# Early-fusion block with 64 experts: weight loads in two transfers each, three under way, requested in a written order

## The diff under test

Every load is made in two transfers of one half each (q = 0, 1), and SyncE waits ahead of each transfer for the third before it (in attention for the second before it). The transfers take turns on four semaphores. A load's landing is announced on one semaphore, `landed`, by SyncE, in the order of a written list of all loads, when SyncE gets to a later transfer; the products wait on its count. Beside the products the loads follow `BESIDE_UP`, where before they followed the loop: w1 8, 9, 7, 10, 11, w2 7, 8, w1 12, 13, w2 9, 10, w1 14, 15, w2 11 to 15.

```diff
@@ attention_phase, sync
-                    load_w1(sp, weights, j, 1)
+                    load_w1(sp, weights, j, IN_ATTENTION)
...
-                    load_w2(sp, weights, j, 1)
+                    load_w2(sp, weights, j, IN_ATTENTION)
@@ up_bias
-                for j in halves_in(i):
-                    pe.wait_ge(weights.w1_in[j % RING1], 16 * (j // RING1 + 1))
+                pe.wait_ge(weights.landed, in_order(1, halves_in(i)))
@@ down
-                for j in halves_in(i):
-                    pe.wait_ge(weights.w2_in[j % RING2], 16 * (j // RING2 + 1))
+                pe.wait_ge(weights.landed, in_order(2, halves_in(i)))
@@ dispatch_expert_phase, sync
-            for i in range(NPAIR):
-
-                sp.wait_ge(h_filled, i + 1)
-                for j in halves_in(i):
-                    if j + RING1 < HALVES:
-                        load_w1(sp, weights, j + RING1)
-
-                if i == 0:
+            for k, j in BESIDE_UP:
+                if k == 2:
+                    sp.wait_ge(y_filled, (j - RING2) // 2 + 1)
+                    load_w2(sp, weights, j)
+                elif j == RING1 - 1:
                     sp.wait_ge(v_filled, VN)
                     sp.wait_ge(shifted, B * ST)
-                    load_w1(sp, weights, RING1 - 1)
-
-                if i >= 1:
-                    sp.wait_ge(y_filled, i)
-                    for j in halves_in(i - 1):
-                        if j + RING2 < HALVES:
-                            load_w2(sp, weights, j + RING2)
+                    load_w1(sp, weights, j)
+                else:
+                    sp.wait_ge(h_filled, (j - RING1) // 2 + 1)
+                    load_w1(sp, weights, j)
+            last_landed(sp, weights)
@@ Weights
-        self.nc, self.landings = nc, []
-        self.w1_in = [a.sem(f"w1_in{j}") for j in range(RING1)]
-        self.w2_in = [a.sem(f"w2_in{j}") for j in range(RING2)]
+        self.nc, self.started = nc, 0
+        self.part_in = [a.sem(f"part_in{q}") for q in range(2 * PARTS)]
+        self.landed = a.sem("landed")
@@ the helpers
-UNDER_WAY = 2
...
+PARTS, UNDER_WAY, IN_ATTENTION = 2, 3, 2
+FIRST_LOADS = [(1, 0), (1, 1), (2, 0), (2, 1), (1, 2), (1, 3), (2, 2), (2, 3)]
+IN_DISPATCH = [(k, j) for j in range(EARLY, EARLY + 3) for k in (1, 2)]
+BESIDE_UP = [(1, 8), (1, 9), (1, 7), (1, 10), (2, 7), (2, 8), (1, 11), (2, 9), (1, 12), (1, 13), (2, 10), (2, 11),
+             (1, 14), (1, 15), (2, 12), (2, 13), (2, 14), (2, 15)]
+LOADS = FIRST_LOADS + IN_DISPATCH + BESIDE_UP
+
+
+def in_order(k, js):
+
+    return max(LOADS.index((k, j)) for j in js) + 1
+
+
+def load(eng, w, k, j, under_way):
+
+    assert LOADS[w.started // PARTS] == (k, j)
+    dst, src = (w.w1s[j % RING1], w.w1[j]) if k == 1 else (w.w2s[j % RING2], w.w2[j])
+    for q in range(PARTS):
+        behind_landed(eng, w)
+        part_landed(eng, w, w.started - under_way)
+        eng.dma_start(dst[:, q, :], src[:, q, :]).then_inc(w.part_in[w.started % (2 * PARTS)], 16)
+        w.started += 1
+
+
+def part_landed(eng, w, n):
+
+    if n >= 0:
+        eng.wait_ge(w.part_in[n % (2 * PARTS)], 16 * (n // (2 * PARTS) + 1))
+
+
+def behind_landed(eng, w):
+
+    n = w.started - UNDER_WAY
+    part_landed(eng, w, n)
+    if n >= 0 and n % PARTS == PARTS - 1:
+        eng.sem_inc(w.landed, 1)
+
+
+def last_landed(eng, w):
+
+    for _ in range(UNDER_WAY):
+        behind_landed(eng, w)
+        w.started += 1
```

More of the change, by code:

```diff
@@ L1981, in select_group @@
                            ident2[:, n:n + PAIR_E - 1:2].unsqueeze(2).to_broadcast([P, GE, EC]))
-UNDER_WAY = 2
[L1987 to L1991, removed]
+PARTS, UNDER_WAY, IN_ATTENTION = 2, 3, 2
[26 more added lines that the diff above has]
+        w.started += 1
 def load_w1(eng, w, j, under_way=UNDER_WAY):
-    behind_landed(eng, w, w.w1_in[j % RING1], 16 * (j // RING1 + 1), under_way)
-    eng.dma_start(w.w1s[j % RING1], w.w1[j]).then_inc(w.w1_in[j % RING1], 16)
+    load(eng, w, 1, j, under_way)
 def load_w2(eng, w, j, under_way=UNDER_WAY):
-    behind_landed(eng, w, w.w2_in[j % RING2], 16 * (j // RING2 + 1), under_way)
-    eng.dma_start(w.w2s[j % RING2], w.w2[j]).then_inc(w.w2_in[j % RING2], 16)
+    load(eng, w, 2, j, under_way)
 def fusion_kernel(nc, i, out):
```

## The computation

```
h = patch_embedding(x)                    # 16x16 patches, real part of an FFT, projection to D = 192
h = concatenate([h, txt], axis=1)         # 325 tokens a batch
h = h + attention(layernorm(h))           # 12 heads, rotary, causal
# soft mixture of n = 64 experts with p = 16 slots each
phi_n = phi * rsqrt(sum(phi**2, 0) + EPS_NORM)
logits = einsum('bmd,npd->bmnp', x, phi_n)
D = softmax(logits, axis=1)               # dispatch
C = softmax(logits.reshape(b, m, n*p))    # combine
Xs = einsum('bmd,bmnp->bnpd', x, D)
hdn = layernorm(Xs, ln_g, ln_b)
hdn = gelu(einsum('bnpd,ndh->bnph', hdn, w1) + b1)      # 192 -> 384
Ys = einsum('bnph,nhd->bnpd', hdn, w2) + b2             # 384 -> 192
h = h + einsum('bsd,bms->bmd', Ys.reshape(b, n*p, d), C)
```

## Where the time went without the edit

| | |
|---|---|
| time, median of 3 (lowest to highest) | 286.23 us (284.5 to 286.93) |
| the profiled execution: time; span of its slowest core (core 4) | 285.29 us; 283.8 us |
| spans of all cores | 280.0, 279.5, 279.3, 279.4, 283.8, 277.2, 279.7, 278.0 us |
| granted TensorE clock, core by core | 0.986, 0.994, 0.994, 0.994, 0.977, 0.991, 0.979, 0.993 |
| busy on core 4: PE, PEld, DVE, ACT, POOL | 89%, 68%, 47%, 36%, 18% |
| 200 to 210 us on core 4: PE busy, granted clock, DMA share, GB/s | 8.41 of 10 us, 0.83, 0.96, 327 |
| 230 to 240 us on core 4 | 6.75 of 10 us, 1.00, 0.94, 317 |
| weight loads, from issue to landing, by destination | 6.5 to 7.7 us (medians), 1152 KB each |

### One profiled run, no edit

The page is one execution under the profiler, slowest core; times in us unless marked ns, Lnnn a source line. Parts: engine busy times, 40 slices in busy tenths (PEclk is TensorE's granted clock), DMA queues, the critical chain, the costliest instruction groups (busy, mean ns, idle before and its releaser), DMA issues.

```text
span 283.8 us, 7098 instructions; the slowest of 8 cores (277.2 to 283.8 us)
## 1 busy us (share of the span) xinstructions
PE 252.3 (89%) x2692; PEld 191.7 (68%) x2695; DVE 133.8 (47%) x345; ACT 102.1 (36%) x224; POOL 52.1 (18%) x95
## 2 busy tenths in 40 slices
PE   7998989999989888899899899989787995979963
PEld 3678967867657677556896698975554771736762
DVE  6437426677586674225583448775220120112133
ACT  2303067641665615653346665552010110111100
POOL 7101110000017661000240001145130320200000
PEclk9999999999999999999999999999799999879998
DMA  6592012000445404545000444368999899999102
GB/s 131 91 183 88 1 33 53 0 0 2 164 173 175 161 0 143 192 169 167 2 0 0 168 168 161 121 236 270 341 291 328 295 322 320 304 286 359 51 2 72
DMA packets 14226, 42.75 MB, mean 151 GB/s; under 512 B 1301, under 2 KB 5930, under 8 KB 14194
## 3 DMA queue, kind: packets, MB, share of 16 engines
q1 hardware_dynamic: 13564, 41.90, 46.7%
q10 hardware_dynamic: 630, 0.40, 0.7%
HBM read 41.80 MB, written 0.50 MB: 149 GB/s over the span
## 4 chain that ended last, share of the span: by engine, by line
PE 40%; issue 5%; DVE 4%; ACT 1%; DVEq 0%; ACTq 0%
PE di_sbank L1567 7%; PE di_mbank L1517 6%; PE di_sbank L1483 6%; PE di_vbank L1583 4%; PE di_sbank L1548 3%; PE di_sbank L530 3%; PE di_sbank L1469 2%; PE di_sbank L1974 2%; DVE all_lg L1856 1%; PE di_sbank L1517 1%; PE di_vbank L1496 1%; PE di_mbank L1974 1%; PE di_mbank L1501 1%; PE di_sbank L1501 1%; PE di_sbank L1431 1%
## 5 line engine op out<-in xcount | busy, mean ns | idle before, releaser
L1102 DVE TENSOR_REDUCE at_mx<-at_vbank 128x1 f32<-128x326 f32 (+2 forms) x44 | 22.3, 555 | 8.5 <-PE at_vbank L722 8.4
L1860 DVE COPY_PREDICATED ys<-all_second,di_sbank 128x192 f32<-128x192 int32 x16 | 5.1, 372 | 36.4 <-ACT ys L1722 36.4
L1856 DVE COPY all_lg<-di_sbank 128x384 f32<-128x384 f32 x16 | 8.9, 557 | 26.9 <-PE di_sbank L1548 26.9
L1583 PE MATMUL di_vbank<-ys,e2s 128*128 128x193 f32 (+1 forms) x96 | 18.9, 336 | 2.7 <-DVE ys L1860 2.7
L1722 ACT COPY ys<-di_sbank 128x192 f32<-128x192 f32 x16 | 4.3, 323 | 46.9 <-PE di_sbank L1567 46.9
L1567 PE MATMUL di_sbank<-wt_w_slot,all_lg 64*32 64x192 f32 x480 | 15.5, 352 | 5.0 <-issue 4.2
L1583 PEld LDWEIGHTS di_vbank<-ys,e2s 128*128 128x128 f32 (+1 forms) x96 | 15.3, 183 | 3.7 <-issue 3.2
L958 ACT CAST at_qT<-at_sbank 128x384 fp32r<-128x384 f32 x24 | 10.5, 493 | 17.1 <-PE at_sbank L685 17.1
L1567 PEld LDWEIGHTS di_sbank<-wt_w_slot,all_lg 64*32 64x32 f32 x480 | 11.3, 113 | 6.7 <-issue 5.9
L1714 ACT ACTIVATE hid<-di_mbank 128x384 f32<-128x384 f32 x8 | 3.9, 490 | 27.7 <-PE di_sbank L1517 27.7
L1548 PEld LDWEIGHTS di_sbank<-all_ident,hid 128*128 128x128 f32 x48 | 7.9, 228 | 8.1 <-issue 8.0
(11 more groups left out here) (303 smaller groups left out, 629.5 us busy)
## 6 DMA issues: line engine op xcount, KB each, us to landing
wt_w_slot<-in_L_ffn_w_dram SPq DMA_DIRECT2D x18, 1152.0 KB, 6.9
late<-in_L_ffn_w_dram SPq DMA_DIRECT2D x6, 1152.0 KB, 7.0
after_phi<-in_L_ffn_w_dram SPq DMA_DIRECT2D x4, 1152.0 KB, 7.7
all_lg<-in_L_ffn_w_dram SPq DMA_DIRECT2D x2, 1152.0 KB, 6.5
w1last<-in_L_ffn_w_dram SPq DMA_DIRECT2D x2, 1152.0 KB, 7.4
pt_img<-in_x_dram SPq DMA_DIRECT2D x6, 196.0 KB, 6.3
phi_in<-in_L_ffn_phi_dram SPq DMA_DIRECT2D x1, 768.0 KB, 8.1
pt_pw_a<-in_L_tok_proj_w_dram SPq DMA_DIRECT2D x1, 216.0 KB, 2.5
```

The source lines that it names most:

```text
L1102: dve.tensor_reduce(mx[u][:, t, h0:h0 + 2 * n - 1:2], o[:, 0:n * keys].rearrange("p (n k) -> p n k", n=n), AX.X, ALU.max).then_inc(v_freed, 1)
L1583: mm = pe.matmul(cbank[t][0:r, b * (D + 1):(b + 1) * (D + 1)], e2s[b][:, i, t * P:t * P + r], ys[:, b, i % YS, :], start=(i == 0 and b == ...
L1856: dve.tensor_copy(hT[:, DT * half:DT * half + DT, :], tbank[:, 0:HID].rearrange("p (t c) -> p t c", t=DT)).then_inc(t_read, 1)
```

## Measured

The edit cost 0.66% of the run time.

The changed kernel took 286.38 us (median of 20 runs, 284.48 to 288.11) against 285.64 us for the kernel before (median of 20 runs, 281.58 to 289.62). The ratio is 1.0066, 95% interval 1.0042 to 1.009: slower by about 1.9 us. (It compares the fast runs alone, so it is not the ratio of the two medians.) In the profiled execution core 4 is again the slowest, at 286.5 us, and the spans of the eight cores run from 277.5 to 286.5 us.

What follows compares the result with a forecast made beforehand. It took TensorE and the weight-load stream as running close together, with instruction-fetch gaps on the slowest core; 2 us from gaps and about 0.5 from the clock gave 286.2 - 2.5 = 283.7 us, between 279.8 and 287.6.

Steps and rivals of the forecast that it cites:

- the stream keeps its length: Weight loads beside the expert products: the change moves no fewer bytes, so the load stream was to stay as long as before.
- strongest counter-case: Beside the products: stream 5% slower, roughly 70 us become 73.5, last product waits on every core, gaps stay; about 289.5 us.
- each announcement comes before its product is due: Landings, announced only when a later load is requested, were still to be announced in the list before their products are due.
- Two readings: Core 5: its last load lands as the last product starts, 12 us before the end; its 277.2 us limits the gain.
- the stated limit of some 4 us: Gain capped at some 4 us, because core 5, at 277.2 us, is already at the end of the load stream.
- late instruction fetches behind the weight stream: Slowest core, inside runs of products: three gaps of 2.09, 3.09 and 2.13 us, read as instruction fetches delayed by weight loads.
- the gaps shrink by a quarter or somewhat more: Slowest core: 1728 KB under way against 2304 KB, 25% less ahead of a fetch; 7.31 us of gaps give back 2 us.
- a wait of 3.6 us on one core: Core 3 waits for second-product weights in the after_phi slot; the written list removes this, not on the core setting the end.
- The 0.5 us: Slowest core, up product: steps after the last gap lose about 2 us to lower granted clock; about 0.5 us comes back.

## Review

### Why the prediction was wrong

The prediction was 283.7 us, 2.5 us less than 286.2. Measured was a ratio of 1.0066 (1.0042 to 1.009), about 1.9 us more. The time lay in the stated range, the direction was the wrong one. All ratios here are to the kernel before, run on the same chip. "Gaps" are TensorE's stops in which it waits for nothing that the profile shows, "waits for weights" those of a product for a load or its announcement, and the "stream" is the time from the first to the last packet of the 18 loads beside the expert products; each is a mean of the eight cores of one profile.

**The main cause.** With half transfers, three under way, at most 1728 KB are requested at a time where it was 2304 KB. The 16 DMA engines then moved weights in 0.886 of the time instead of 0.935, and the stream took 72.2 us instead of 68.9. It had time to spare before: SyncE waited 12.2 us a core for a product to free a slot, now 1.7 us. The products wait for the stream instead. Their waits for weights went from 0.8 to 3.2 us a core, and on all eight cores of the profile the last second product waits for the last load. With whole loads, two under way, and the written order and announcements kept, the kernel took 284.8 us, ratio 0.9979 (0.9928 to 1.003); with the half transfers kept and the old order put back, 1.0081 (1.0038 to 1.0124). So the lost time is that of the split with its depth, not of the list. It is lost beside the products: the first second product starts at 202.4 us in both profiles (means of the eight cores). That the length of the stream follows the depth is shown by changing only the number of half transfers under way: 2, 3 and 4 give a stream of 92.9, 72.2 and 67.5 us, and with 2 the ratio was 1.0858 (1.0794 to 1.0923). With the last two loads cut to a ninth of each row it was 1.0004 (0.9959 to 1.0048). A cost of each transfer is not the reason, for with four under way the halves ran no slower than whole loads. Why the engines run dry at three is only argued: a new transfer is requested when SyncE sees the last of the 16 engines done with an old one, and the engines that were done earlier may then have less queued.

**The step that failed: the stream keeps its length.** The prediction let the cut in queued bytes help the instruction side and took no price for it on the load side. It named the price as its strongest counter-case (a stream slower by 5%, the last product waiting on every core), and this is what came: 68.9 to 72.2 us is 4.8%. It was sized too high there, at about 289.5 us, since the length was added whole to gaps that stay. The waits for weights grew by 2.4 us a core, not by 3.3. With the same step fell another, that each announcement comes before its product is due: it came late on all eight cores. Two readings were off besides. On the core that ran at the end of its loads, the last product started 10.6 us before the end and not 12 us; and that core, at 277.2 us against 283.8, does not give the stated limit of some 4 us to the gain.

**The gaps: their nature was read rightly, their size was luck.** The prediction read the stops of 2 to 3 us inside runs of products as late instruction fetches behind the weight stream. The packets in the traces bear this out. The profile of the changed kernel has an instruction queue that moved 22 packets of 16 KB:

```profile
q8 instruction: 22, 0.36, 0.5%
```

Every gap ends 1.0 to 1.6 us after one of them has landed: 29 of 29 gaps before, 25 of 25 after, 179 of 179 in the eight kernels, where a moment taken at random in this part lies so in about 7% of cases. On the slowest core, for instance, a gap of the kernel before runs from 236.70 to 239.79 us, and the packet landed at 238.52. That this queue is TensorE's is inferred from these times. With a quarter of the bytes in nearly all of the loads beside the products, which leaves out part of the weights, the gaps fell to 0.6 us, and the kernel took 273.59 us, ratio 0.9661 (0.9605 to 0.9717). The packets take as long there as with full loads (medians of 0.95 to 0.96 us) but begin earlier in the program. From the twelfth packet on, a packet began in the mean when TensorE had started 4359 of the instructions on record (matmuls and weight loads) with the quarter loads, 4388 with two half transfers under way, 4439 with three and 4445 with four. So the transfer of a packet is not slow, it starts late; what holds it up before it starts was not looked at further.

The Trainium skill, "Runtime: NRT & Kernel Launch", section "Instruction fetch mechanics", says that the sequencer refills its instruction memory in 16 KiB blocks through a DMA queue of its own and that the cost is mostly hidden. The packet size agrees; the cost is not hidden here, at 3.7 us a core and up to 2.6 us in one stop.

The prediction had the gaps shrink by a quarter or somewhat more, in proportion to the bytes queued. They went from 4.8 to 3.7 us a core, 23% less, but on the slowest core only from 8.0 to 7.4 us, and the cores differ so much that 1.1 us is not clear of noise. The proportion itself does not hold: with 2304 KB under way the gaps were 4.8 us (before), 4.0 us (whole loads with the new list) and 7.4 us (four half transfers). What orders the six kernels with full loads is how full the stream kept the DMA engines: shares of 0.73, 0.886, 0.886, 0.931, 0.935 and 0.961 go with gaps of 1.8, 3.7, 4.0, 4.0, 4.8 and 7.4 us.

**The gain and the loss hang together.** A stream that keeps the engines less full makes TensorE's gaps smaller and its waits for weights longer; the prediction wanted the first and a stream of the old length. From before to after the gaps fell by 1.1 us and the waits rose by 2.4 us, 1.3 us worse, and the mean span of the cores in the two profiles rose by 1.2 us, from 279.6 to 280.8. Single profiles carry no more than that: with whole loads and the new list the two together rose by 0.9 us as well (gaps 4.0, waits 2.5), and the kernel was no slower, for the profile of the kernel before is a quick one (its runs beside the experiments had a mean span of 280.8 us, those with whole loads 280.5). Four half transfers under way took away all waits for weights and lost as much: gaps of 7.4 us, ratio 1.0085 (1.0031 to 1.0139).

**The order: worth little.** The prediction had the written order take away a wait of 3.6 us on one core, for a second-product load that stood behind two first-product loads, without moving the end. That wait did go, but two waits of 3.1 us together for announcements took its place on that core, as the whole stream was later. With half transfers in either order the times can't be told apart (1.0081 and 1.0066). Announcing landings in order through SyncE cost no time that could be measured.

**The clock.** The 0.5 us that the prediction took for it was never tested by itself. On the slowest core the granted clock was 0.977 before and 0.984 after, in one profile each.

### What to carry to other kernels

Where a load stream and an engine run level, the number of bytes under way is a setting with a price on both sides: read the length of the stream (its DMA share and GB/s), the time that its queue waits for free slots, and the engine's unexplained stops together, since a change that helps one can hand the time to the other. A stream that "moves the same bytes" does not keep its length when fewer of them are requested at a time. When an engine stops for no reason that the profile shows, compare the ends of the stops with the packets of the instruction queue. Moving fewer bytes beside the products is the only change of those tried that lowered both (gaps of 0.6 us and waits for weights of 0.2 us, ratio 0.9661, with part of the weights left out).

### What the runs showed of the hardware that was not expected

How steeply the rate falls with depth: half transfers of 576 KB moved 315 GB/s with four under way, 294 with three and 229 with two. And transfers of half the size are not slower by themselves: four of 576 KB (67.5 us for the 18 loads) did at least as well as two of 1152 KB (68.9 and 70.5 us), with the same bytes under way. The Trainium skill, "DMA: Bandwidth & Descriptors", section "Rules for kernel authors", asks for 128 partitions and at least 1 MiB in one DMA for the highest bandwidth. Here 576 KB were enough once 2304 KB were under way, so in this case the measurement puts the bytes under way ahead of the size of one transfer.

And TensorE's stops line up with its instruction packets: all 179 gaps of the eight kernels end 1.0 to 1.6 us after a 16 KB packet of the instruction queue has landed, and they grow from 1.8 to 7.4 us a core as the weight stream fills the DMA engines from 0.73 to 0.961 of the time.
